# Two chained cross-attention layers: the softmax division goes from a 128x256 reciprocal to 32x32 transposes and 128x8 reciprocals

### What does this kernel compute?

```python
# layer 0
a = layer_norm(ctx); Q = heads(x @ Wq.T); K = heads(a @ Wk.T); V = heads(a @ Wv.T)
attn = softmax(where(mask, Q K^T / 4, -inf)); x = x + tanh(gate) * (merge(attn V) @ Wo.T)
# layer 1
q = heads(layer_norm(x) @ q_w + q_b); k, v = heads(ctx @ k_w + k_b), heads(ctx @ v_w + v_b)
hidden = x + merge(softmax(q k^T / 4) v) @ cproj_w + cproj_b
out = hidden + gelu(layer_norm(hidden) @ fc_w + fc_b) @ proj_w + proj_b
```

### What does the change do?

The sums are brought to columns by a transpose of each 32x32 square: `o_tr[32q + t, 32c + d]` is `o_raw[32q + d, 32c + t]`, so the sum of query `32c + t` stands in column `32c + 16` of its row, 8 sums to a partition. DVE takes the reciprocal of these 8 columns (`o_rec`, 128x8), POOL multiplies `o_tr` in place by `o_rec` broadcast over 32 columns, and a second transpose on DVE puts the result into `o_t`. `o_den` is gone. DVE's step 1 is in unit 1 as before, POOL's product moves from unit 2 to unit 1, and DVE's step 2, the second transpose, is in unit 3 and waits for POOL (`o_scaled`). `o_ready` now comes from DVE's step 2. No transfer is moved.

```diff
             def output(G, g):
-                pool.wait_ge(den_step, 3 * G + 3)
-                pool.tensor_tensor(o_t[:, g, :], o_raw[:, :], o_den[:, :], ALU.mult).then_inc(o_ready, 1)
+                pool.wait_ge(den_step, 2 * G + 2)
+                tr = o_tr[:, :].rearrange("p (c d) -> p c d", d=32)
+                pool.tensor_tensor(tr, tr, o_rec[:, :].unsqueeze(2).broadcast_to([P, T // 32, 32]), ALU.mult
+                                   ).then_inc(o_scaled, 1)
...
-                    if blk.attends and u % NT == 2 and (blk.n0 > 0 or u >= NT):
+                    if blk.attends and u % NT == 1 and (blk.n0 > 0 or u >= NT):
                         output(blk.group(u // NT) - 1, (u // NT - 1) % NG)
...
                 if step == 0:
-                    hold(dve, acc_saved, G + 1)
-                    dve.stream_shuffle(o_den[:, :], o_raw[:, :], [DH] * 32).then_inc(den_step, 1)
-                    return
-                half = slice(P * (step - 1), P * step)
-                dve.wait_ge(den_step, 3 * G + 1)
-                dve.reciprocal(o_den[:, half], o_den[:, half]).then_inc(den_step, 1)
+                    dve.wait_ge(acc_saved, G + 1)
+                    dve.transpose(o_tr[:, :], o_raw[:, :]).then_inc(den_step, 1)
+                elif step == 1:
+                    dve.wait_ge(den_step, 2 * G + 1)
+                    dve.reciprocal(o_rec[:, :], o_tr[:, :].rearrange("p (c d) -> p c d", d=32)[:, :, DH]
+                                   ).then_inc(den_step, 1)
+                else:
+                    dve.wait_ge(o_scaled, G + 1)
+                    dve.transpose(o_t[:, g, :], o_tr[:, :]).then_inc(o_ready, 1)
...
-                    if divides and u % NT in (1, 2):
-                        divide(blk.group(u // NT) - 1, (u // NT - 1) % NG, u % NT)
+                    if divides and u % NT in (1, 3):
+                        divide(blk.group(u // NT) - 1, (u // NT - 1) % NG, (u % NT + 1) // 2)
```

More of the change, by code:

```diff
@@ L276, in build @@
         o_raw = sb("o_raw", [P, T])
-        o_den = sb("o_den", [P, T])
+        o_tr = sb("o_tr", [P, T])
+        o_rec = sb("o_rec", [P, T // 32])
         o_t = sb("o_t", [P, NG, T])
@@ L332, in build @@
         den_step = sem("den_step")
+        o_scaled = sem("o_scaled")
         o_ready = sem("o_ready")
```

### What did one profiled run look like?

How to read it: one execution, slowest core, us unless ns; L and a number is a source line. 1 busy time by engine, 2 the same in 40 slices (tenths; PEclk the granted TensorE clock), 3 DMA queues, 4 the chain that set the end, 5 groups by cost and what they waited for, 6 DMA issues and landing times.

```text
span 1944.6 us, 83424 instructions
## 1 busy us (share of the span) xinstructions
PE 1808.8 (93%) x37468; PEld 1169.8 (60%) x37468; DVE 1409.1 (72%) x2389; ACT 1247.0 (64%) x2271; POOL 484.7 (25%) x498
## 2 busy tenths in 40 slices
PE   5889989999899999999899998999999999999986
PEld 4245647665566657666476665766566565766653
DVE  3677777777678786787777776777767777687752
ACT  2166756776576765777666775677657776576763
POOL 2041014103241042411423133410324104211130
PEclk8799999999999999999999999999999999999998
DMA  6434343351433534243431525325142343324100
GB/s 150 128 93 110 92 125 93 87 136 34 124 74 91 126 84 108 55 120 81 124 96 43 143 67 129 75 83 135 46 123 70 86 124 101 92 57 125 35 8 7
DMA packets 149786, 178.90 MB, mean 92 GB/s; under 512 B 35860, under 2 KB 113853, under 8 KB 149429
## 3 DMA queue, kind: packets, MB, share of 16 engines
q1 hardware_dynamic: 147285, 170.67, 33.6%
q10 hardware_dynamic: 2144, 2.90, 0.7%
HBM read 125.33 MB, written 48.16 MB: 89 GB/s over the span
## 4 chain that ended last, share of the span: by engine, by line
PE 69%; DVE 15%; DMA 5%; ACT 4%; POOL 3%; issue 2%; SPq 2%; ACTq 0%
PE p_misc L1116 23%; PE p_mx L1116 14%; PE p_sc L1116 14%; PE p_acc L1165 13%; DVE maxes L878 7%; DVE rest L958 3%; PE p_misc L1186 3%; ACT parts L734 2%; DMA scr_max<-max_rows 2%; DVE parts L969 1%; DVE o_den L906 1%; DMA ctxn<-in_ctx_dram 1%; ACT prob L788 1%; POOL parts L633 1%; POOL z L649 1%
## 5 line engine op out<-in xcount | busy, mean ns | idle before, releaser
L878 DVE TENSOR_REDUCE maxes<-p_mx 128x1 f32<-128x802 f32 x1024 | 980.2, 981 | 250.3 <-PE p_mx L1116 245.9
L788 ACT ACTIVATE prob<-p_sc 128x512 f32<-128x512 f32 (+1 forms) x1664 | 960.7, 598 | 230.4 <-PE p_sc L1116 208.6
L1116 PE MATMUL p_sc<-qst,kst 100*32 100x256 bf16 x13056 | 708.4, 274 | 23.5 <-ACT prob L788 16.7
L1116 PE MATMUL p_mx<-kst,qst 97*32 97x401 bf16 x8192 | 582.3, 341 | 34.4 <-DVE maxes L878 32.3
L1116 PEld LDWEIGHTS p_sc<-qst,kst 100*32 100x32 bf16 x13056 | 402.0, 97 | 291.2 <-ACT prob L788 86.9
L1165 PE MATMUL p_acc<-prob,vals 128*17 128x256 f32 x6656 | 543.0, 383 | 0.3 <-ACT prob L788 0.3
L1116 PEld LDWEIGHTS p_mx<-kst,qst 97*32 97x32 bf16 x8192 | 240.5, 96 | 75.6 <-DVE maxes L878 65.6
L633 POOL TENSOR_TENSOR parts<-rest,parts 128x512 bf16<-128x512 f32 (+1 forms) x144 | 140.4, 975 | 574.7 <-DVE parts L969 574.6
L1165 PEld LDWEIGHTS p_acc<-prob,vals 128*17 128x17 f32 x6656 | 196.9, 98 | 107.1 <-issue 63.7
L1116 PE MATMUL p_misc<-wv,ctxt 128*32 128x256 f32 x3136 | 199.5, 382 | 2.2 <-DVE rest L958 2.2
L1116 PE MATMUL p_misc<-ctxt,wk 128*32 128x512 f32 (+1 forms) x1952 | 190.5, 501 | 10.1 <-ACT z L766 8.2
(11 more groups left out here) (143 smaller groups left out, 1067.6 us busy)
## 6 DMA issues: line engine op xcount, KB each, us to landing
kst<-scr_k SPq DMA_DIRECT2D x384, 200.1 KB
scr_k<-parts SPq DMA_DIRECT2D x96, 384.0 KB, 3.2
ctxn<-in_ctx_dram SPq DMA_DIRECT2D x64, 384.0 KB
qst<-scr_q SPq DMA_DIRECT2D x384, 32.0 KB, 2.8
scr_q<-parts SPq DMA_DIRECT2D x16, 384.0 KB, 3.1
xin<-in_x_dram SPq DMA_DIRECT2D x8, 256.0 KB, 2.6
out_dram<-y SPq DMA_DIRECT2D x8, 256.0 KB, 2.0
scr_k<-parts SPq DMA_DIRECT2D x32, 48.8 KB, 2.4
```

Of the source, the lines that this page charges most:

```text
L788: act.activation(prob[0:rows, u % 2, 2 * half:2 * half + 2, :].rearrange("p h t -> p (h t)"), p_sc[0:rows, half, :], ACT.Exp).then_inc(exp ...
L878: dve.tensor_reduce(maxes[:, c:c + 1], p_mx[:, c % 2, :, 0:CW], AX.XY, ALU.max).then_inc(chunk_done, 1)
L1116: ins = mm(into[r0:r1, :], weights[:, r0:r1], moving, start=start, stop=stop)
```

### How long did it take before?

| | |
|---|---|
| median of the runs | 1950.42 us (1949.88 the lowest; the third run, 3190.32, stands apart) |
| the profiled execution | 1946.4 us, of it 1944.6 us span from the first to the last instruction |
| mean granted clock of TensorE | 0.977 |
| PE, PEld busy | 1808.8 us (93%), 1169.8 us (60%) |
| DVE, ACT, POOL busy | 1409.1 us (72%), 1247.0 us (64%), 484.7 us (25%) |

### Faster or slower?

The kernel now needs 0.64% less time.

The changed kernel takes 1941.27 us (median of 20 runs) against 1955.97 us of the kernel before, measured with it. The ratio on record is **0.9936, interval 0.9924 to 0.9949**, or some 12.5 us less (10 to 15); the two medians, 14.7 us apart, lie at the upper end of that. The predicted 1945 us and its range hold, and "within 2%" does. (On the prediction's base, 1950.4 us, the ratio gives 1938.) But the sum forecast 5.3 us, so more than half of the gain came from somewhere the prediction had not looked. Chips differ by up to 8 us on the same kernel, so from here on only ratios against the kernel before on the same chip are compared.

A forecast was written before the change was run, and what follows sets the result against it. PE, 93% busy, was taken as the bound, so only its waits for DVE could pay. Terms 1.9 + 0.9 + 0.9 + 0.6 + 1.0 = 5.3 us gave 1945 us from a base of 1950.4; range 1928 to 1957, 8 times in 10.

The forecast's parts named there:

- DVE's prices: Division on DVE: transposes 0.44 us each, short reciprocal 0.20; 1.24 us less a group, 79 us less of DVE's 1409.
- rivals C and D: C: transposes dear, kernel slower, 1978 us, chance 0.08. D: transposes stand behind POOL's tiles, 1952 to 1960, chance 0.07.
- (a): Even blocks 2 to 12, units 15 and 16: K's rest starts 0.31 us earlier without DVE's backlog; 1.9 us in six.
- (b): Even blocks 2 to 12, unit 30: PE's chunk behind the second reciprocal, some 0.15 us a block, 0.9 us in six.
- (c): Odd blocks 3 to 13, units 16 and 28: K's rest waits for ACT and the division was hidden; no gain.
- (d): Blocks 1 and 14, units 28 to 30: K's rest starts earlier, up to ACT's part; 0.43 us each, 0.9 us.
- Rival B: Gain absorbed: ACT and PE's own order take back all but the last division; 1949 us, chance 0.15.
- (e): Block 15: the whole 0.56 us behind the second reciprocal comes back.
- (f): The last division, with nothing beside it: 3.14 us becomes 2.14 us, 1.0 us less.
- POOL's product: POOL's 128x256 multiplication in the division: 0.73 us as before, hidden, since POOL is idle three quarters of the time.
- rule against it: POOL's operations can stretch DVE's: a 128x8 cast took 0.48 us beside context tiles, where that size takes 0.17.
- Rival A: The division's share of the chain, 19 us, comes back whole; 1930 us, chance 0.17.

### Why was the prediction right, and where its sum was short?

*DVE's prices, and rivals C and D:* right. Transposes at the shuffle's price, reciprocal and DVE's total within 0.02 us and 5 us. (The lower bound of 0.17 us was misread, since DVE's smallest groups take 0.13 to 0.15 us; the sum does not use it.)

*(a) Units 15 and 16:* right place, too large: 0.18 us a block, 1.1 us in six, for 1.9. The rest's 0.65 us held only while it was queued behind another operation; from idle it is 0.75, and that takes back a third.

*(b) Unit 30:* 0.17 for 0.15; the gain shows one unit later, in unit 31. *(c) Odd blocks, nothing:* right.

*(d) Blocks 1 and 14:* unit 30 is 0.37 us shorter in both, but unit 31 is longer by 0.8 to 1.3 us in block 1 and 0.1 to 0.5 in block 14. Rival B was true here: nothing is left of the 0.9 us, and block 1 loses 0.4 to 0.9. What stands in the way in block 1 is a transfer: ACT's part of K waits for the store of an earlier part (`scr_k`), 4.00 us before and 4.44 after, and PE behind it for an exponential, 1.08 and 1.90 us. The rows of ACT, before and after:

```profile
275.61 0.69 ACT L734 ACTIVATE parts<-p_misc,cols 128x512 bf16<-128x512 f32 x1 [4.00 <-DMA scr_k<-parts]
```

```profile
275.13 0.69 ACT L738 ACTIVATE parts<-p_misc,cols 128x512 bf16<-128x512 f32 x1 [4.44 <-DMA scr_k<-parts]
```

Why the store lands no earlier was not followed up.

*(e) Block 15:* 0.74 in unit 17 for 0.56, and 0.37 in unit 5, which the sum had not listed.

*(f) The last division:* 1.18 for 1.0: 0.11 us of the difference is the product, which takes 0.62 with its broadcast operand, not 0.73, and the rest shorter handoffs. The time from the last unit's start to the end averages 39.9 us in the eight profiles with the new division and 41.8 in the five with the old; the other 0.7 of these 1.9 us lies behind WO's start, where the granted clock differs from one execution to the next (in the first profile of after, WO's first 32 matmuls took 3.64 us); that the change causes it is not shown.

*The step that failed* is **POOL's product**: "hidden, since POOL is idle three quarters of the time". True of POOL's time, and the wrong question. The product waits at the head of POOL's list for DVE's second reciprocal (POOL is idle ahead of it for 562.9 us over the run before and 459.4 after), and what stands behind it waits too. Twice that reaches PE: the cube in block 15 (3.75 us in units 31 to 33) and the context tiles that run late into unit 8's maxima (2.0 to 2.9 us in six blocks). The working had looked at what waits behind the new wait on DVE, and not at what stood behind the old wait on POOL, which the change shortens. The "rule against it" was in fact a gain: the cast of the earlier trace rows is the very operation that the change moves out of POOL's way.

The measured terms: 1.1 + 1.0 (units 16, 31) + 2.0 to 2.9 (unit 8) + 1.1 + 3.75 (block 15) + 1.2 (last division) - 0.4 to 0.9 (block 1) = 9.3 to 10.7 us, at the lower end of the interval of 10 to 15. The 2 to 3 us to its middle are open. The granted clock is a candidate, not shown: 0.7 us behind the last division in the means above, and over whole runs on one chip a mean of 0.976 in 21 runs of the kernel before against 0.978 in seven of the run with POOL's product back in unit 2, whose units are as long as the changed kernel's. A part of that is the 1.7 us of block 15, which the sum has.

The forecast was right by the breadth of its range, and by luck: the kernel before took 5.6 us more here than the base of 1950.4 on which the forecast stood, and the gain was some 7 us more than its sum, two misses that partly cancel. Rival A's 1930 was a way to name more gain, but for the wrong place, since the odd blocks did not move.

### What carries over to other kernels?

Price an edit on one engine by the lists it releases on the others: for each instruction that waits for the edited one, look at what is queued behind it there, however idle that engine is. And before moving work on POOL, look at which of DVE's small operations it will lie beside: two subtractions of 0.17 us beside POOL's steps of the GELU cost a unit 1.66 us here, and the one after it 1.3 us in most blocks, at the lower clock.

### What did the runs show of the hardware?

- DVE's 32x32 transposes of 128x256 in fp32 take 0.44 us, as much as the shuffle of the same shape, and keep that beside POOL's tiles.
- A reciprocal costs by its columns: 0.941 us for 128, 0.184 for 8.
- POOL's product of 128x256 took 0.618 us with one operand broadcast from 128x8, 0.734 with two full ones.
- Beside POOL's two-input steps of the GELU, DVE's subtractions of 128x8 ended when POOL did (within 0.03 us). The Trainium skill, "SBUF — State Buffer", section "SBUF: two separate sides", says that POOL and a DVE operation in a two-port mode or with two SBUF inputs shut each other out for the whole instruction; those rows agree. Beside POOL's one-input context tiles the subtraction does not: the one at 1029.99 ended at 1030.48, 0.65 us before POOL's run did, and one in block 4, wholly beside such a tile, kept its 0.17 us. There the measurement decides: the subtractions that were hit lost 0.24 to 0.32 us in unit 8, not the rest of the tile. Casts of 128x8 were stretched there too, and the one at 1029.46 ended at 1029.95, with POOL's tile (1029.93); in which mode they ran no run here shows.
